# New orders of the in-order engines in four phases, with more buffer slots in the second node pass

### What does this kernel compute?

```python
edge_index = jnp.stack([src, dst])
x = _layernorm(x + _L0_gnn_ref(...), axis=-1)      # filtered messages
x = _layernorm(x + _L1_gnn_ref(x, edge_weight, src, dst), axis=-1)
x = _layernorm(x + _L2_gnn_ref(...), axis=-1)      # attention, 4 heads
x = _layernorm(x + _L3_gnn_ref(...), axis=-1)      # attention, 8 heads

# in L0: the edge filter, ssp(v) = softplus(v) - log 2
W = ssp(e_ji_basis @ fw1.T + fb1) @ fw2.T + fb2
# in L1: three rounds of
msgs = vals[:, None] * h[col]
h = l2_normalize(segment_sum(msgs, row))
# in L2: h = x @ W, every node also has an edge to itself
e = leaky(a_src[src] + a_dst[dst])
e_exp = exp(e - segment_max(e, dst)[dst])
alpha = e_exp / segment_sum(e_exp, dst)[dst]
out = segment_sum(h[src] * alpha, dst) + bias
out = relu(out); out = out / max(norm(out), 1e-12)
```

### What does the change do?

Sort with edge filters: hidden products, softplus, filter products and bias move a step later, the first node pass too, and two buffers of the softplus get four slots. Propagation round 2: on TensorE the two finder stages stand ahead of the segment products, on VectorE the masks come first and the squares ahead of the pick, and the scaling is a step later. Second node pass: product and all behind it a step later, 4 slots for 3 (`x`, `x3`, `y`), 4 for 2 (`h`), 8 for 6 (`rec`), `shift` directly behind the root steps, the copy of the product as two stages around the copy of the transposed rows. Attention two: a second buffer of PSUM for the transposed scores, and new orders on TensorE, ScalarE and VectorE. No arithmetic changes. The diff is cut: left out are slot counts that follow from those shown.

```diff
@@ -800,7 +800,7 @@
...
-        self.pre, self.log, self.soft = (sb(m, [P, 2, 2, 256]) for m in ("pre", "log", "soft"))
+        self.pre, self.log, self.soft = (sb(m, [P, n, 2, 256]) for m, n in (("pre", 4), ("log", 4), ("soft", 2)))
...
         act.activation(self.eaT[:, t.slot(2), :], self.ps_t[0:BASIS, 0, :], ACT.Copy).then_inc(s("eaT_sb"), 1)
 
     def softplus_act(self, act, t):
-        s, c, u = self.s, self.c, t.slot(2)
+        s, c, u = self.s, self.c, t.slot(4)
         pre, log = self.pre[:, u, :, :], self.log[:, u, :, :]
         act.wait_ge(s("hidden"), t.g + 1)
-        if not t.early(2):
-            act.wait_ge(s("soft"), t.g - 1)
+        if not t.early(4):
+            act.wait_ge(s("soft"), t.g - 3)
         for f in range(2):
             last = act.activation(pre[:, f, :], self.ps_z[:, f, :], ACT.Identity, bias=c.fb1[:, f:f + 1])
         last.then_inc(s("pre"), 1)
...
+        s, u, v = self.s, t.slot(2), t.slot(4)
         dve.wait_ge(s("log"), t.g + 1)
         if not t.early(2):
             dve.wait_ge(s("filter"), t.g - 1)
-        dve.scalar_tensor_tensor(out=self.soft[:, u, :, :], in0=self.pre[:, u, :, :], scalar=0.0, in1=self.log[:, u, :, :],
+        dve.scalar_tensor_tensor(out=self.soft[:, u, :, :], in0=self.pre[:, v, :, :], scalar=0.0, in1=self.log[:, v, :, :],
                                  op0=ALU.max, op1=ALU.add).then_inc(s("soft"), 1)
 
...
+                      node(p, 2, lambda t: n1.store(sp, t)) + unit(p, 4, lambda t: ef.store(sp, t)))
             d1.reload(sp, final)
             for u in range(4):
...
-                      unit(p, 1, lambda t: ef.softplus_dve(dve, t)) + unit(p, 2, lambda t: ef.add_bias(dve, t)) +
-                      node(p, 1, lambda t: n1.shift_rows(dve, t)) + node(p, 0, lambda t: n1.statistics(dve, t)))
+                      unit(p, 2, lambda t: ef.softplus_dve(dve, t)) + unit(p, 3, lambda t: ef.add_bias(dve, t)) +
+                      node(p, 2, lambda t: n1.shift_rows(dve, t)) + node(p, 1, lambda t: n1.statistics(dve, t)))
...
-                      unit(p, 0, lambda t: ef.hidden(pe, t)) + unit(p, 1, lambda t: ef.filters(pe, t)))
+                      unit(p, 1, lambda t: ef.hidden(pe, t)) + unit(p, 2, lambda t: ef.filters(pe, t)))
                 if counter:
...
                 if p in nodes or p in units:
-                    weave(act, unit(p, 0, lambda t: ef.copy(act, t)) + node(p, 1, lambda t: n1.apply(act, t)) +
-                          node(p, 0, lambda t: n1.scale(act, t)) + unit(p, 0, lambda t: ef.softplus_act(act, t)))
+                    weave(act, unit(p, 0, lambda t: ef.copy(act, t)) + node(p, 2, lambda t: n1.apply(act, t)) +
+                          node(p, 1, lambda t: n1.scale(act, t)) + unit(p, 1, lambda t: ef.softplus_act(act, t)))
...
             elif n == 2:
-                weave(pe, [(0, GROUPS, 1, 0, lambda t: finder.rows(pe, t)), (5, GROUPS, 1, 0, inside),
-                           (1, GROUPS, 1, 0, lambda t: finder.look(pe, t))], 4)
+                weave(pe, [(0, GROUPS, 1, 0, lambda t: finder.rows(pe, t)), (1, GROUPS, 1, 0, lambda t: finder.look(pe, t)),
+                           (5, GROUPS, 1, 0, inside)], 4)
             else:
...
                 last.then_inc(s("h_own"), 1)
-            lags = (2, 6, 7) if n == 2 else (0, 3, 4)
+            lags = (2, 6, 8) if n == 2 else (0, 3, 4)
...
                 finder.split(dve)
-                weave(dve, [(0, GROUPS, 1, 0, lambda t: finder.mark(dve, t)), (1, GROUPS, 1, 0, lambda t: finder.pick(dve, t)),
-                            (4, GROUPS, 1, 0, masks), (7, GROUPS, 1, 0, squares)], 4)
+                weave(dve, [(4, GROUPS, 1, 0, masks), (0, GROUPS, 1, 0, lambda t: finder.mark(dve, t)), (7, GROUPS, 1, 0, squares),
+                            (1, GROUPS, 1, 0, lambda t: finder.pick(dve, t))], 4)
...
@@ -1751,27 +1751,28 @@
...
-        x, x3, y = sb("x", [P, 3, K4, D]), sb("x3", [P, 3, K4, D]), sb("y", [P, 3, K4, D])
-        rec = sb("rec", [P, 6, K4, 2 * HALF])
-        xT, h, square = sb("xT", [P, 2, 2, ROWS]), sb("h", [P, 2, K4, D]), sb("square", [P, K4, D])
+        x, x3, y = (sb(n, [P, 4, K4, D]) for n in ("x", "x3", "y"))
+        rec = sb("rec", [P, 8, K4, 2 * HALF])
+        xT, h, square = sb("xT", [P, 2, 2, ROWS]), sb("h", [P, 4, K4, D]), sb("square", [P, K4, D])
...
-        log, fac = sb("log", [P, 3, 2, K4]), sb("fac", [P, 3, 3, K4])
+        log, fac = sb("log", [P, 4, 2, K4]), sb("fac", [P, 4, 3, K4])
...
-        sent2 = [s(f"sent2_{u}") for u in range(6)]
-        loaded, sent3, senty = ([s(f"{n}{u}") for u in range(3)] for n in ("loaded", "sent3_", "senty"))
-        x2 = lambda t: rec[:, t.slot(6), :, 0:D]
+        sent2 = [s(f"sent2_{u}") for u in range(8)]
+        loaded, sent3, senty = ([s(f"{n}{u}") for u in range(4)] for n in ("loaded", "sent3_", "senty"))
+        x2 = lambda t: rec[:, t.slot(8), :, 0:D]
+        stage = lambda lag, fn: (lag, NG, 1, 0, fn)
...
-                if not t.early(3):
-                    sp.wait_ge(s("x2"), t.g - 2)
-                sp.dma_start(x[:, t.slot(3), :, :], node_rows(c.a_dram, t.g)).then_inc(loaded[t.slot(3)], 16)
+                if not t.early(4):
+                    sp.wait_ge(s("x2"), t.g - 3)
...
-            skewed(sp, NG, [(0, load), (5, lambda t: store(t, c.x2_dram, rec, 6, "prod_read", sent2, 2)),
-                            (8, lambda t: store(t, c.x3_dram, x3, 3, "x3_done", sent3)),
-                            (9, lambda t: store(t, c.out, y, 3, "y_done", senty))], 6)
...
+            weave(sp, [stage(0, load), stage(6, lambda t: store(t, c.x2_dram, rec, 8, "prod_read", sent2, 2)),
+                       stage(9, lambda t: store(t, c.x3_dram, x3, 4, "x3_done", sent3)),
+                       stage(10, lambda t: store(t, c.out, y, 4, "y_done", senty))])
...
             def sum_up(t):
-                v = t.slot(3)
+                v = t.slot(4)
                 dve.wait_ge(s("n_newton"), 3 * t.g + 3)
-                if not t.early(3):
-                    dve.wait_ge(sent3[v], 16 * t.turn(3))
-                    dve.wait_ge(s("y_done"), t.g - 2)
+                if not t.early(4):
+                    dve.wait_ge(sent3[v], 16 * t.turn(4))
+                    dve.wait_ge(s("y_done"), t.g - 3)
                 for k in range(K4):
-                    last = dve.scalar_tensor_tensor(out=x3[:, v, k, :], in0=h[:, t.slot(2), k, :], scalar=rn[:, t.slot(2), k:k + 1],
+                    last = dve.scalar_tensor_tensor(out=x3[:, v, k, :], in0=h[:, v, k, :], scalar=rn[:, t.slot(2), k:k + 1],
...
-            roots = [(lag, lambda t, fn=fn, n=n: fn(t, n)) for n in range(3) for lag, fn in ((6, n_root), (7, b_root), (2, a_root))]
-            skewed(dve, NG, roots + [(6, sum_up), (2, shift), (1, measure), (7, out)], 6)
+            roots = [(lag, lambda t, fn=fn, n=n: fn(t, n)) for n in range(3) for lag, fn in ((7, n_root), (8, b_root), (2, a_root))]
+            weave(dve, [stage(lag, fn) for lag, fn in roots + [(2, shift), (7, sum_up), (8, out), (1, measure)]])
...
-                u = t.slot(2)
+                u = t.slot(4)
                 pool.wait_ge(s("prod_read"), 2 * t.g + 2)
-                if not t.early(2):
-                    pool.wait_ge(s("z"), t.g - 1)
+                if not t.early(4):
+                    pool.wait_ge(s("z"), t.g - 3)
                     pool.sem_inc(s("held"), 1)
-                    pool.wait_ge(s("squared"), t.g - 1)
+                    pool.wait_ge(s("squared"), t.g - 3)
                 pool.sem_inc(s("held"), 1)
-                pool.tensor_scalar(h[:, u, :, :], rec[:, t.slot(6), :, HALF:HALF + D], 0.0, None, ALU.max).then_inc(s("relu"), 1)
+                pool.tensor_scalar(h[:, u, :, :], rec[:, t.slot(8), :, HALF:HALF + D], 0.0, None, ALU.max).then_inc(s("relu"), 1)
...
-            skewed(pool, NG, [(4, positive), (8, twice)], 6)
+            weave(pool, [stage(5, positive), stage(9, twice)])
...
-            def own_h(t):
-                v = t.slot(6)
-                for b in range(2):
-                    act.wait_ge(s("prod"), 2 * t.g + b + 1)
-                    last = act.activation(rec[:, v, 2 * b:2 * b + 2, HALF:2 * HALF], prod[:, 2 * b:2 * b + 2, 0:HALF], ACT.Copy)
-                    last.then_inc(s("prod_read"), 1)
+            def own_h(t, b):
+                act.wait_ge(s("prod"), 2 * t.g + b + 1)
+                act.activation(rec[:, t.slot(8), 2 * b:2 * b + 2, HALF:2 * HALF], prod[:, 2 * b:2 * b + 2, 0:HALF], ACT.Copy)\
+                   .then_inc(s("prod_read"), 1)
...
-                v = t.slot(3)
-                if not t.early(6):
-                    act.wait_ge(s("z"), t.g - 5)
-                    act.wait_ge(sent2[t.slot(6)], 16 * t.turn(6))
+                v = t.slot(4)
+                if not t.early(8):
+                    act.wait_ge(s("z"), t.g - 7)
+                    act.wait_ge(sent2[t.slot(8)], 16 * t.turn(8))
```

(88 more changed lines are left out.)

### What does the profiler show before the change?

One profiled execution on the slowest core, in us unless ns is written; L12 is line 12 of the kernel. 1 busy time (PEld: TensorE's weight loads), 2 busy tenths in 40 slices (PEclk: granted clock), 3 DMA queues, 4 the chain that ended last, 5 costly groups with the idle time before them and its releaser, 6 DMA issues. The chain is left out here.

```text
span 7005.9 us, 85506 instructions
## 1 busy us (share of the span) xinstructions
PE 4428.5 (63%) x17854; PEld 2899.6 (41%) x17854; DVE 4670.3 (67%) x15966; ACT 2953.6 (42%) x7609; POOL 4226.9 (60%) x3928
## 2 busy tenths in 40 slices
PE   5469674326888866566422238777756666568886
PEld 3347452115666644444211124444434333334443
DVE  7768775655666657555433338888868888857776
ACT  1236363322333326333322237777734444534443
POOL 3667364546777757543488854544466666577775
PEclk7779897557888878766655557887765555588886
DMA  2442347774333327433466647666654444233332
GB/s 72 128 73 67 75 126 181 255 215 125 122 118 119 123 68 244 134 101 98 128 143 143 144 121 264 261 257 260 260 204 121 125 124 124 83 103 109 108 108 70
DMA packets 762312, 999.08 MB, mean 143 GB/s; under 512 B 353702, under 2 KB 561776, under 8 KB 749437
## 3 DMA queue, kind: packets, MB, share of 16 engines
q1 hardware_dynamic: 581916, 647.65, 29.4%
q0 software_dynamic: 180064, 348.06, 18.1%
HBM read 571.34 MB, written 480.27 MB: 150 GB/s over the span
## 5 line engine op out<-in xcount | busy, mean ns | idle before, releaser
L1601 PE MATMUL l_acc<-l_x,l_same 128*128 128x256 f32 x1200 | 487.4, 576 | 736.6 <-DMA l_x<-h_rows,l_at 480.3
L1601 PEld LDWEIGHTS l_acc<-l_x,l_same 128*128 128x128 f32 x1200 | 333.8, 292 | 855.7 <-issue 400.7
L1526 POOL DMA_INDIRECT l_x<-h_rows,l_at x400 | 436.3, 1091 | 345.1 <-ACT l_at L1632 231.1
L1935 PE MATMUL n_prod<-wg,n_xT 128*128 128x264 f32 x1568 | 619.8, 533 | 0.0
L1860 POOL TENSOR_SCALAR n_h<-n_rec 128x1024 f32<-128x1024 f32 x98 | 275.2, 2808 | 523.5 <-ACT n_rec L1884 427.3
L760 PE MATMUL so_rank<-so_hot,ltri 128*128 128x256 bf16 x800 | 272.3, 340 | 469.1 <-DVE so_hot L658 463.9
L552 DVE BATCH_NORM_STATS2 n_stats<-n_x 128x6 f32<-128x256 f32 x1176 | 412.7, 413 | 44.1 <-DMA n_x<-a_rows 36.5
L1198 PE MATMUL l_pa<-w3T,l_soft 128*128 128x256 f32 x800 | 299.1, 554 | 167.8 <-DVE l_soft L1266 167.8
L1935 PEld LDWEIGHTS n_prod<-wg,n_xT 128*128 128x128 f32 x1568 | 352.1, 248 | 114.7 <-issue 33.6
L1130 POOL DMA_INDIRECT l_xs<-x_in,l_at x200 | 274.6, 1373 | 141.4 <-ACT l_at L1225 83.8
L1536 POOL DMA_INDIRECT a_rows<-l_h,l_at_last x200 | 320.0, 1600 | 60.9 <-issue 60.6
(11 more groups left out here) (451 smaller groups left out, 14651.6 us busy)
## 6 DMA issues: line engine op xcount, KB each, us to landing
x_rows<-n_rec SPq DMA_DIRECT2D x98, 1056.0 KB, 5.9
h_rows<-l_h SPq DMA_DIRECT2D x100, 512.0 KB, 3.4
l_old<-h_rows SPq DMA_DIRECT2D x100, 512.0 KB, 5.2
n_x<-x_in SPq DMA_DIRECT2D x98, 512.0 KB, 5.4
a_rows<-n_y SPq DMA_DIRECT2D x98, 512.0 KB, 4.6
n_x<-a_rows SPq DMA_DIRECT2D x98, 512.0 KB, 4.0
x_rows<-n_x SPq DMA_DIRECT2D x98, 512.0 KB
out<-n_y SPq DMA_DIRECT2D x98, 512.0 KB, 6.1
```

The source lines that it names most:

```text
L1526: pool.indirect_dma_start(x[:, u, k, :], None, table[:, :], bass.IndirectOffsetOnAxis(ap=at[:, u, k:k + 1], axis=0), bounds_check=rows - 1 ...
L1601: last = pe.matmul(acc[:, t.slot(accs), k, :], same[:, t.slot(4), k, :], x[:, t.slot(4), k, :], start=True, stop=True)
L1935: last = pe.matmul(prod[:, k, 0:HALF], xT[:, u, f, k * P:(k + 1) * P], c.wg[:, f, :], start=False, stop=(f == 1))
```

### How fast was the old version?

| | us |
|---|---|
| median of three runs | 7026.24 |
| lowest and highest | 6998.19, 7033.41 |
| profiled execution, its own time | 7007.67 |
| its span | 7005.9 |
| TensorE matmuls busy | 4428.5 (63%) |
| VectorE busy | 4670.3 (67%) |
| ScalarE busy | 2953.6 (42%) |
| GpSimd busy | 4226.9 (60%) |

### What happened to the run time?

The change takes the kernel from 7012.2 to 6544.2 us (medians of four runs each): ratio 0.934, 95% interval 0.930 to 0.937. That is 468 us less, against 181 us that were forecast, and outside the range.

What follows compares the result with a forecast made beforehand. No engine is full where the change acts; in-order engines waiting for one another hold the kernel. 7026 - 85 - 70 - 40 = 6831, put at 6845 us as some waits will move; range 6730 to 6975 us.

Steps and rivals of the forecast that it cites:

- attention two: Attention two: of VectorE's 2.26 us wait a step for the exponential, 1.7 us goes in 50 steps, -85 us.
- second node pass: Second node pass: busiest engine idle 1.9 us a step, of which 0.7 us goes, 98 steps, -70 us.
- sort and propagation round 2 together: Sort and propagation round 2: part of the idle time goes, 20 us for each phase, -40 us.
- the softplus chain: Sort: an untold part of VectorE's 72 us idle time, within the 20 us taken for that phase.
- The way to slower: Second node pass: TensorE's clock held at the lower level, 150 us more, 7051 us; slower given 0.05.

### Why was the prediction wrong?

**The direction and the places.** The forecast was 6845 us, some 180 us faster, with a range of 6730 to 6975. The kernel took 6544 us, 468 faster. Three terms were given: attention two -85, second node pass -70, sort and propagation round 2 together -40. Measured by the length of the phases: attention two -79 (from its first gather to its last scatter), second node pass -39, sort -158 and propagation rounds 2 and 3 together -202.

**The step that failed** is the last term, 40 us for the sort and round 2. The prediction saw that of 200 us in round 2 VectorE was idle 96 and TensorE 69, and that in the sort VectorE was idle 72 of 300 us, said that the rows do not tell what of this belongs to the edited stages, and put 20 us on each. It set the size of a change of order by caution and not by a loop read from the timeline. The two phases gave 360 of the 465 us by which the profiled execution got shorter.

**Main cause of the outcome, round 2 (about 200 us).** A step took 10.0 us although no engine was busy for more than 6.5 of them. The finder looks up places for the gathers: TensorE makes the finder products, VectorE picks the places out of them. The masks and the segment products, which sum the gathered rows, belong to an earlier group of edges. One timeline step would have shown why it was slow: pick (VectorE), masks (VectorE), segment products (TensorE), finder products (TensorE) and the next pick each waited for the one before, 10.4 us from pick to pick. The segment products were in this loop only because VectorE made their masks behind the pick and TensorE ran them ahead of the finder products. A new order on VectorE alone, masks first and squares ahead of the pick, made the kernel 189 us faster (6828.5 for 7017.5 us); the stretch from the first to the last places found fell from 466.4 to 269.8 us, and to 265.3 with the whole change. A step then takes 5.4 to 5.5 us, and GpSimd's transfers with the 0.3 us between them fill it. Moving the finder products ahead on TensorE, and nothing else, gave 82 us, as by the waits a second loop through ScalarE's scaling then held the round: VectorE waited 114 us in 350 for the row that ScalarE copies behind the scaling. Scaling a step later, and nothing else, gave nothing that can be measured (7007.5 for 7017.5 us), although ScalarE's wait for VectorE was the longest of the stretch, 253.7 us of 400. What the masks' new place gives without that of the squares was not tried.

**Second cause, the first node pass in the sort (about 140 us).** The prediction looked there only for the softplus chain. Of the four passes of the sort the first, third and last carry pieces of the first node pass. In the kernel before VectorE stood 74.1 us in the first pass and 121.5 in the last for node rows that were still in flight. The first pass (us in total, times, longest):

```profile
DVE n_x L913 <- DMA n_x<-x_in: 74.1, 23, 6.1
```

In the change the statistics of these rows come one node step later and the load does not. With the load one node step earlier instead, and no other edit, the wait fell to 19.7 us in the first pass and to 62.2 in the last, the kernel was 142 us faster (6875.2 for 7017.5 us), and the first and last pass gained 50 and 73 us, against 47 and 67 with the change. The pass with the edge filter alone gained 9 us with the change; the third, with both, gained 21 us, which the earlier load did not give. So the softplus chain is worth between 9 and some 30 us; its share was not separated. The Trainium skill (Perfetto Trace Analysis, DMA Optimizations) says that it may make sense to give loads and stores to different engines that issue DMA; here both are on one queue, where a load stood behind the store of an earlier step and the waits for the sort's transfers. Two queues were not tried; one step of lead was enough for the wait to fall by half.

**Attention two (-85 forecast, -79 measured).** The reading was that VectorE stood 2.26 us a step for the exponential, through a total, through the transposed scores, which waited for the running maximum. The waits of the kernel before, in 700 us:

```profile
PE l_ps_max L2020 <- DVE l_run_max L2145: 220.0, 38, 6.0
...
POOL l_xs L1989 <- issue: 151.8, 152, 7.8
DVE l_msg L2181 <- ACT l_prob L2082: 83.7, 37, 2.3
```

In the trace after, the first and the last of these are gone, GpSimd waits nowhere for more than 0.3 us, and a step takes 17.0 us for 18.5. The waits view of 530 us now has:

```profile
ACT l_total L2091 <- PE l_ps_acc L2049: 235.7, 115, 7.6
PEld l_ps_acc L2049 <- DVE l_carry L2194: 95.1, 31, 6.1
PE l_ps_acc L2049 <- DVE l_carry L2194: 73.8, 31, 5.4
...
POOL l_own L1990 <- issue: 38.1, 125, 0.3
POOL l_xs L1990 <- issue: 37.8, 124, 0.3
POOL x_rows L1999 <- issue: 37.2, 122, 0.3
```

TensorE and ScalarE wait in the carry chain, but GpSimd has the least room: its 375 transfers take 416 us and the 0.3 us gaps 113, together 529 of the 530. So the step is now held by GpSimd's issue, which the prediction named as close behind; VectorE, forecast to run almost without a gap, is still idle 60 us of the 530. A transfer also takes longer, 1.11 us on average for 1.02 before, and why was not isolated. The parts of this edit were not run one by one, so the account is read from the traces and not shown by a run.

**Second node pass (-70 forecast, -39 measured).** The forecast took 0.7 us of VectorE's idle time off each of 98 steps; the phase gave 0.4. (The 980 us that it divided by 98 hold about 96 steps, as a step took 10.2 us; that is not the miss.) Two waits that the edit aimed at did fall: ScalarE's for the transposed rows from 107.6 us in 900 to 7.1 in 850, that for the shift from 89.8 to 25.6 us. But of the whole phase VectorE was idle 208 us before and 162 after, 47 less and not 70, and busy 827 before and 835 after, 8 more. Part of the idle time moved: VectorE's wait for the first norm's inverse root from ScalarE grew, here in 900 us of the phase before and in 850 after:

```profile
DVE n_work L575 <- ACT n_rs L566: 3.1, 12, 0.3
```

```profile
DVE n_work L575 <- ACT n_rs L566: 36.6, 77, 0.5
```

Which part of the edit moved it was not tried. Of the busy time the last norm on VectorE (`L603`) grew, from 212 us in all to 227 (median 491 ns an instruction before, 644 after), and other instructions of the phase took back half of that. In the timeline after, this norm stands beside both products of GpSimd:

```profile
4261.69 3.02 POOL L1861 TENSOR_SCALAR n_h<-n_rec 128x1024 f32<-128x1024 f32 x1 [4.57 <-ACT n_rec L1883]
...
4263.98 2.57 DVE L603 TENSOR_SCALAR n_x<-n_x,n_mv,n_fac 128x256 f32<-128x256 f32 x4
...
4264.70 2.27 POOL L1850 TENSOR_SCALAR n_y<-n_x,n_fac 128x256 f32<-128x256 f32 x4
```

In the kernel before such steps exist too: four instructions took 2.54 us beside both products (at 4612.00) and 1.68 us beside the second alone (at 4604.03). The Trainium skill (SBUF — State Buffer, SBUF: two separate sides) says that VectorE in some modes and GpSimd share a pair of ports which one of them holds for a whole instruction while the other blocks. The trace agrees so far as that the same instruction took between 380 and 1160 ns; that the port is the reason was not isolated.

**The way to slower** was TensorE's clock falling in the second node pass. It did not happen: the granted clock there was 0.79 before and 0.80 after.

### What carries over to other kernels?

Where no engine is full, follow one step in the timeline from an instruction back to the same instruction one step earlier: the chain that closes on itself is the time of the step, and an order that takes one link out of it is worth the difference to the next longest loop or to the busiest engine (here 10.0 us a step, 8.3 with the next loop left, 5.4 with GpSimd full). The longest wait need not lie on that loop; removing it may only move the wait, as the later scaling did. On a queue that issues loads and stores in order, a load's lead over its user is what remains after the waits ahead of it; one more step of lead was worth 142 us here, with the order of no compute engine touched.

### What did the runs show of the hardware?

In round 2 the granted clock of TensorE changed with nothing but the order of the work. The same products ran at a mean granted clock of 0.69 before (260 us busy in a stretch of 400) and 0.96 after (166 us busy in 230); with VectorE's new order alone it was 0.99, with TensorE's alone 0.86. The eight segment matmuls of one step took 3.78 us before and 1.89 us after, which is the ratio of the two levels, 1.2 and 2.4 GHz. With the loop closed TensorE stood idle up to 3.7 us at a time, and the slower products were themselves links of that loop. How much of the 201 us is the clock's and how much the order's was not separated by a run. An estimate from the two timelines: at the upper level the segment products are 1.9 us shorter and the finder products 1.0 (1.9 for 2.9), so the closed chain of 10.4 us would still take 7.5, against the 5.4 of the changed order. The Trainium skill (Perfetto Trace Analysis, Matmul Optimizations) says that TensorE's power follows its use and that matmuls should run back to back; these windows agree, as the round with fewer waits is the one at the higher clock. Attention two did not show it: its steps got shorter and the granted clock there went from 0.58 to 0.55.
